# A two-layer decoder on eight cores: first B row spread by TensorE, output weights scaled by VectorE, late B/C projections in split form, query weights loaded last

### What does this kernel compute?

```python
# layer 0 mixer: d = 512 channels (4 tiles of 128), 16 states, 256 tokens
B, C = (u @ W_x)[..., R:R+16], (u @ W_x)[..., R+16:]
dt   = softplus((u @ W_x)[..., :R] @ W_dt + b_dt)
state[n] = exp(dt * A[n]) * state_before[n] + dt * u * B[n]     # along the tokens
y        = sum_n C[n] * state[n] + D * u

# layer 1 mixer: 64 heads of 64 features, 8 groups of B and C, chunks of 32 tokens
h_BC = silu(conv4(x @ in_proj_w.T))            # hidden 4096, B 8 x 128, C 8 x 128
Gm   = einsum('bcihn,bcjhn->bcijh', C_c, B_c)
M    = Gm * exp(segsum(A * dt))
y    = einsum('bcijh,bcjhp->bcihp', M, hid_c) + ... + D * hid
yg   = y * silu(gate)
out  = (norm_w * (yg * rsqrt(mean(yg * yg) + eps))) @ out_proj_w.T
```

### Which lines change?

1. Mamba: the first B row is no longer read back from DRAM. TensorE multiplies a broadcast identity column with the on-chip B/C tile and so writes row 0 to all partitions of half a PSUM bank; this product stands between the second and third of the four dt products. VectorE reads it from there. The bank belongs to the decays of row 1, so their reset and their start wait for the first drive. The 1 MB of the thought block's first weights (d1) is loaded after the B and C rows, and ScalarE waits for it at row 2, where it waited at row 0.
2. SSD: the two scalings of output weights in each step move from ScalarE to VectorE, behind the low part of z and ahead of the segment sums.
3. SSD: the B/C projections of rounds 3 to 7 use split weights. GpSimd makes the high parts in the thought block and the low parts six steps ahead of use. Each round's 4 products become 12 in split form.
4. The 4 MB of query and output weights of attention are loaded at the end of the SSD block's queue of loads, since the high parts lie in their place until then. Three waits of the thought block move to other engines.

```diff
-PIECES = (0, 1, 4, 8, 12, 16)
+PIECES = (1, 4, 8, 12, 16)
@@ stage_mamba
+        first_b = psum[:, MC // 2, TOK:2 * TOK]
@@ sync
-            sh.thought_small.load(sp, io)
-            sh.thought_up.load(sp, io)
+            sh.thought_small.load(sp, io)
...
                 sp.dma_start(c_far(j), bc_dram[MS + n, :].partition_broadcast(P)).then_inc(c_far_loaded, 16)
+            sh.thought_up.load(sp, io)
             sh.thought_down.load(sp, io)
@@ tensor
             for m in range(MC):
+                if m == MC // 2:
+                    pe.wait_ge(const_made, 3)
+                    pe.wait_ge(bc_ready, 1)
+                    pe.matmul(first_b, sh.ident[0:2 * MS, 0:1].broadcast_to([2 * MS, P]), bc[:, :], start=True, stop=True).then_inc(b_mm, 1)
                 pe.matmul(psum[:, m, 0:TOK], w_dt[:, m * P:(m + 1) * P], dt_in[:, :], start=True, stop=True).then_inc(dt_mm, 1)
@@ scalar
             for n in range(MS):
+                if n == 1:
+                    act.wait_ge(first_driven, 1)
...
-                if n == 0:
+                if n == 2:
                     sh.thought_up.wait(act)
...
-                if n < 2 * PARTED:
-                    w, piece = piece_at(n)
+                if 2 <= n < 2 + 2 * PARTED:
+                    w, piece = piece_at(n - 2)
                     act.activation(w.parts[0][:, piece], w.rest[:, piece], ACT.Copy).then_inc(first_made, 1)
@@ vector
-            v.memset(psum[:, DECAY:DECAY + 4, 0:2 * TOK:TOK], 0.0).then_inc(resets_made, 1)
+            v.memset(psum[:, DECAY:DECAY + 2, 0:2 * TOK:TOK], 0.0).then_inc(resets_made, 1)
...
-                v.wait_ge(b_loaded[0], 16)
-                link.mark(drive_by(v, 0, part))
+                v.wait_ge(b_mm, 1)
+                link.mark(drive_by(v, 0, first_b, part))
             link.wait()
+            v.memset(psum[:, decay_bank(1):decay_bank(1) + 2, 0:2 * TOK:TOK], 0.0).then_inc(first_driven, 1)
+            v.wait_ge(first_driven, 1)
@@ ahead_attention
-    late.w_q, late.w_o = late.tile("a_w_q", [P, KC, KVH, REP * HD]), late.tile("a_w_o", [P, QH, DM])
+    late.q = Ahead(sh, "attention_q", ctx)
+    late.under_q = late.q.under("s_bc_hi", [P, NB, KC * P], F32R)
+    late.w_q, late.w_o = late.q.tile("a_w_q", [P, KC, KVH, REP * HD]), late.q.tile("a_w_o", [P, QH, DM])
@@ stage_thought
+        @block.gpsimd
+        def _(pool):
+            came.wait_feat(pool)
+            sh.ssd.wait(pool)
+            for r in range(FIRST_SPLIT, SG):
+                pool.tensor_copy(sh.ssd.bc_parts[0][:, r:NB:SG, :], raw_bc[:, r:NB:SG, :]).then_inc(bc_hi_made, 1)
+            pool.wait_ge(bc_hi_made, SG - FIRST_SPLIT)
...
+                if i == 0:
+                    sh.wait_thirds(pe)
...
+            act.wait_ge(sh.rope.made, 8)
...
-            v.wait_ge(sh.rope.made, 8)
@@ stage_ssd, sync (at its end)
+            sp.wait_ge(bc_mm, NQ)
+            sh.attention_late.q.load(sp, io)
@@ stage_ssd, tensor
-                project(bc_bank(r), lambda f, c: k.w_bc[:, f * SG + r, c, :]).then_inc(bc_mm, 1)
+                if r < FIRST_SPLIT:
+                    mm = project(bc_bank(r), lambda f, c: k.w_bc[:, f * SG + r, c, :])
+                else:
+                    pe.wait_ge(x_lo_made, 1)
+                    pe.wait_ge(bc_lo_made, r - FIRST_SPLIT + 1)
+                    for f in range(2):
+                        for c in range(KC):
+                            mm = split_products(pe, bank(bc_bank(r))[:, f, :], [part[:, f * SG + r, c * P:(c + 1) * P] for part in k.bc_parts],
+                                                (x.hi[:, c, :], x.lo[:, c, :]), c == 0, c == KC - 1)
+                mm.then_inc(bc_mm, 1)
@@ stage_ssd, scalar
-                    q = (i - 1) % RING_OUT
-                    act.wait_ge(out_loaded[q], 16 * ((i - 1) // RING_OUT) + 16)
-                    for f in range(2):
-                        act.activation(w_out[:, q, f, :], w_out[:, q, f, :], ACT.Copy,
-                                       scale=k.norm_w[:, 2 * (i - 1) + f:2 * (i - 1) + f + 1]).then_inc(w_scaled, 1)
@@ stage_ssd, gpsimd
+                for r in at(i, 3 * STEPS):
+                    rows = slice(r, NB, SG)
+                    pool.tensor_tensor(k.bc_parts[1][:, rows, :], raw_bc[:, rows, :], k.bc_parts[0][:, rows, :],
+                                       ALU.subtract).then_inc(bc_lo_made, 1)
@@ stage_ssd, vector
                 if is_split(i + 1):
                     make_w_lo(v, i + 1, 1)
+                if exists(1):
+                    q = (i - 1) % RING_OUT
+                    v.wait_ge(out_loaded[q], 16 * ((i - 1) // RING_OUT) + 16)
+                    for f in range(2):
+                        v.tensor_scalar(w_out[:, q, f, :], w_out[:, q, f, :], k.norm_w[:, 2 * (i - 1) + f:2 * (i - 1) + f + 1], None,
+                                        ALU.mult).then_inc(w_scaled, 1)
                 for r in at(i, 2 * STEPS - 1):
                     segments(r)
```

More of the change, by code:

```diff
@@ L411, in stage_mamba @@
             "bc_mm", "dt_in_mm", "dt_in_ready", "bc_ready", "bc_stored"))
+        b_mm, first_driven = s("m_b_mm"), s("m_first_driven")
         dt_mm, dt_positive, abs_made, log_done, dt_ready, dtu_ready = (s("m_" + n) for n in (
@@ L457, in stage_mamba, with drive_by @@
         block = Programs()
-        def drive_by(eng, n, part=slice(0, MC)):
+        def drive_by(eng, n, row, part=slice(0, MC)):
             shape = [P, part.stop - part.start, TOK]
-            return eng.tensor_tensor(drive[:, n % SLOTS, part, :], dtu[:, part, :], b_all[:, n, :].unsqueeze(1).broadcast_to(shape),
-                                     ALU.mult)
+            return eng.tensor_tensor(drive[:, n % SLOTS, part, :], dtu[:, part, :], row.unsqueeze(1).broadcast_to(shape), ALU.mult)
         @block.sync
@@ L529, in _ @@
                     pool.wait_ge(scan_done, n - SLOTS + 1)
-                drive_by(pool, n).then_inc(drive_ready, 1)
+                drive_by(pool, n, b_all[:, n, :]).then_inc(drive_ready, 1)
                 if n - 2 in FAR:
@@ L550, in split_late @@
             pool.wait_ge(ctx_lo_made, 1)
-        sh.split_late = split_late
+        sh.split_late, sh.wait_thirds = split_late, lambda eng: eng.wait_ge(third_made, 2 * PARTED)
         @block.tensor
@@ L584, in _ @@
             for m in range(MC):
+                if m == MC // 2:
+                    pe.wait_ge(const_made, 3)
+                    pe.wait_ge(bc_ready, 1)
+                    pe.matmul(first_b, sh.ident[0:2 * MS, 0:1].broadcast_to([2 * MS, P]), bc[:, :], start=True, stop=True).then_inc(b_mm, 1)
                 pe.matmul(psum[:, m, 0:TOK], w_dt[:, m * P:(m + 1) * P], dt_in[:, :], start=True, stop=True).then_inc(dt_mm, 1)
             pe.wait_ge(diag_made, MC)
-            pe.wait_ge(bc_ready, 1)
             for m in range(MC):
@@ L885 @@
 NB = 2 * SG
+FIRST_SPLIT = 3
 NF = SI // P
 class Ahead:
-    STAGES = ("positions", "ids", "thought_small", "thought_up", "thought_down", "experts", "thought", "attention_split", "ssd_d", "ssd", "attention", "moe")
+    STAGES = ("positions", "ids", "thought_small", "thought_up", "thought_down", "experts", "thought", "attention_split", "ssd_d", "ssd", "attention", "attention_q", "moe")
     def __init__(self, sh, stage, ctx, side=None):
@@ L901, in tile, with under @@
         return self.into(self.plain(source, shape, dt), source, spread)
+    def under(self, name, shape, dt):
+        with ExitStack() as ctx:
+            return ctx.enter_context(self.nc.sbuf_tensor(name, shape, dt, side=self.side))
     def into(self, t, source, spread=False):
@@ L983, in ahead_attention @@
     late.ctx_val, late.ms = late.plain("a_ctx_val", [P, KVH, NT, HD]), late.plain("a_ms", [P, KVH, NS])
-    late.w_q, late.w_o = late.tile("a_w_q", [P, KC, KVH, REP * HD]), late.tile("a_w_o", [P, QH, DM])
+    late.q = Ahead(sh, "attention_q", ctx)
+    late.under_q = late.q.under("s_bc_hi", [P, NB, KC * P], F32R)
+    late.w_q, late.w_o = late.q.tile("a_w_q", [P, KC, KVH, REP * HD]), late.tile("a_w_o", [P, QH, DM])
     return late
@@ L993, in ahead_ssd @@
     w.neg_a = w.plain("s_neg_a", [SH, 1])
+    w.bc_parts = [sh.attention_late.under_q, w.under("s_bc_lo", [P, NB, KC * P], F32R)]
     w.w_bc = w.tile("s_w_bc", [P, NB, KC, P])
@@ L1207, in stage_thought @@
         gate, mixed = sb("f_gate", [P, NT, DM]), sb("f_mixed", [P, NT, DM])
+        sb("f_apart", [P, 128])
         thought = sb("f_thought", [P, KC])
@@ L1218, in stage_thought @@
         s = sh.sem
-        v_link = s("f_v_link")
+        v_link, bc_hi_made = s("f_v_link"), s("f_bc_hi_made")
         u_ready, sq_ready, thought_summed, pre_ready, hid_ready, dot_ready, thought_ready = (s("f_" + n) for n in (
@@ L1236, in stage_thought @@
         block = Programs()
+        raw_bc = sh.ssd.w_bc[:, :, :, :].rearrange("p b c n -> p b (c n)")
+        @block.gpsimd
[5 more added lines that the diff above has]
+            pool.wait_ge(bc_hi_made, SG - FIRST_SPLIT)
         @block.tensor
```

(4 more changed lines are left out.)

### What does the profiler show before the change?

How to read it: one execution, slowest core, us unless ns; L and a number is a source line. 1 busy time by engine, 2 the same in 40 slices (tenths; PEclk the granted TensorE clock), 3 DMA queues, 4 the chain that set the end, 5 groups by cost and what they waited for, 6 DMA issues and landing times.

```text
span 405.3 us, 6748 instructions; the slowest of 8 cores (399.1 to 405.3 us)
## 1 busy us (share of the span) xinstructions
PE 352.7 (87%) x2292; PEld 272.6 (67%) x2292; DVE 265.7 (66%) x675; ACT 267.9 (66%) x575; POOL 177.9 (44%) x158
## 2 busy tenths in 40 slices
PE   7948878889799748889998999879999799999993
PEld 6623222388678537777897887769787589977772
DVE  1679989978555647995687867745367784424212
ACT  3766975455154547757989889797537689984222
POOL 0059999919600035876549567662205431000000
PEclk9977989999855659999999999999999999999998
DMA  6498800008920015672645745633009850000000
GB/s 164 144 213 276 282 4 1 0 2 235 322 91 2 2 59 155 128 159 60 133 102 180 150 78 134 113 88 88 2 1 290 228 125 2 0 2 0 2 1 13
DMA packets 32679, 40.84 MB, mean 101 GB/s; under 512 B 20364, under 2 KB 22700, under 8 KB 31533
## 3 DMA queue, kind: packets, MB, share of 16 engines
q1 hardware_dynamic: 32645, 40.41, 38.7%
HBM read 38.09 MB, written 0.21 MB: 95 GB/s over the span
## 4 chain that ended last, share of the span: by engine, by line
PE 37%; ACT 11%; DVE 6%; issue 4%; DMA 2%; SPq 2%; POOL 1%; DVEq 0%; ACTq 0%; POOLq 0%
PE psum L1675 5%; PE psum L2248 4%; PE psum L2558 4%; PE psum L1757 3%; ACT L237 3%; PE psum L188 3%; PE psum L190 2%; PE psum L189 2%; PE psum L2576 2%; PE psum L1745 2%; PE psum L2238 2%; DVE s_acc L2011 2%; PE psum L2201 2%; PE psum L2255 1%; PE psum L244 1%
## 5 line engine op out<-in xcount | busy, mean ns | idle before, releaser
L237 ACT ACT_TABLE_LOAD x38 | 48.8, 1283 | 1.5 <-PEq L2768 0.8
L2011 DVE SCALAR_TENSOR_TENSOR s_acc<-psum,s_conv,s_acc 128x255 f32<-128x255 f32 (+2 forms) x96 | 38.8, 474 | 15.9 <-ACT s_acc L1828 15.9
L461 POOL TENSOR_TENSOR m_drive<-m_dtu,m_b_all 128x1024 f32<-128x1024 f32 x15 | 35.5, 2383 | 23.6 <-DVE m_dtu L742 23.6
L758 DVE TENSOR_TENSOR_SCAN m_state<-psum,m_drive 128x1024 f32<-128x1024 f32 x16 | 36.4, 2283 | 2.5 <-POOL m_drive L461 1.9
L608 PE MATMUL psum<-m_read,ident 128*128 128x512 f32 x52 | 27.9, 666 | 8.5 <-DVE m_read L770 8.4
L677 ACT ACTIVATE psum<-m_dt,m_a 128x255 f32<-128x255 f32 x64 | 26.7, 462 | 11.7 <-DVE m_state L758 8.5
L1757 PE MATMUL psum<-s_ring_out,s_yg 128*128 128x256 f32 x128 | 32.1, 396 | 1.3 <-DVE s_yg L2056 1.3
L1757 PEld LDWEIGHTS psum<-s_ring_out,s_yg 128*128 128x128 f32 x128 | 24.5, 198 | 4.8 <-ACT s_ring_out L1878 1.2
L1967 POOL TENSOR_TENSOR s_sq_sum<-s_sq_sum,s_sq 128x512 f32<-128x512 f32 x15 | 19.2, 1278 | 16.4 <-ACT s_sq L1884 16.3
L608 PEld LDWEIGHTS psum<-m_read,ident 128*128 128x128 f32 x52 | 9.9, 208 | 22.6 <-DVE m_read L770 13.5
L1936 POOL TENSOR_TENSOR s_d_eye<-s_d,s_eye_c 128x512 f32<-128x512 f32 x4 | 5.5, 1385 | 40.4 <-POOLq L2682 40.4
(11 more groups left out here) (385 smaller groups left out, 1044.3 us busy)
## 6 DMA issues: line engine op xcount, KB each, us to landing
s_ring_in<-in_s_w_in SPq DMA_DIRECT2D x32, 256.0 KB, 4.9
x_w_gu<-in_x_w_gu SPq DMA_DIRECT2D x1, 4224.0 KB
s_ring_out<-in_s_w_out SPq DMA_DIRECT2D x16, 256.0 KB, 5.2
x_w_dn<-in_x_w_dn SPq DMA_DIRECT2D x1, 2112.0 KB
f_d_w<-in_f_d_w SPq DMA_DIRECT2D x2, 1024.0 KB, 12.1
s_w_bc<-in_s_w_bc SPq DMA_DIRECT2D x1, 2048.0 KB, 10.4
a_w_q<-in_a_w_q SPq DMA_DIRECT2D x1, 2048.0 KB, 15.9
a_w_o<-in_a_w_o SPq DMA_DIRECT2D x1, 2048.0 KB, 21.9
```

The lines of the kernel that those rows point to most:

```text
L237: act.add_instruction(mybir.InstLoadActFuncSet(name=self.nc.get_next_instruction_name(), act_func_set_id=TABLE_OF[function]))
L461: return eng.tensor_tensor(drive[:, n % SLOTS, part, :], dtu[:, part, :], b_all[:, n, :].unsqueeze(1).broadcast_to(shape), ALU.mult)
L758: v.tensor_tensor_scan(flat(state, n % SLOTS), decay, flat(drive, n % SLOTS), 0.0, ALU.mult, ALU.add).then_inc(scan_done, 1)
L2011: ins = v.scalar_tensor_tensor(out=dst[:, f, back:SEQ], in0=bank(b)[:, f, 0:SEQ - back], scalar=k.conv[:, row, SK - 1 - back:SK - back], i ...
```

### What were the times without the change?

| | before |
|---|---|
| median of 3 runs | 406.99 us (406.54 to 407.35) |
| profiled execution | 407.06 us, span of the slowest core 405.3 us |
| spans of the 8 cores | 399.1 to 405.3 us |
| mean granted TensorE clock of the slowest core | 0.915 |
| busy: TensorE, VectorE, ScalarE, GpSimd | 352.7, 265.7, 267.9, 177.9 us |
| longest stages by the trace | Mamba 0 to about 65, SSD about 147 to 298, attention to 365, experts to the end |

### What was predicted before the run?

Bounds were the start of Mamba, where VectorE waits, and the SSD block, paced by TensorE, later by a ScalarE and VectorE loop. Terms -1.0 - 1.3 + 0.8 = -1.5, plus a little for ScalarE's freed time, gave 405.0 us, range 401.5 to 409.0.

### Did it help?

The kernel now needs 1.3% more time.

| | before | after |
|---|---|---|
| median time | 407.21 us (5 runs, 406.54 to 407.66) | 411.68 us (5 runs, 410.63 to 414.86) |
| ratio | | 1.0128, 95% interval 1.0095 to 1.0160 |
| spans of the 8 cores in the profiled execution | 399.1 to 405.3 us | 406.7 to 413.2 us |

The change made the kernel 4.5 us slower. In some executions one die ran at a lower clock than the other; those executions, and those cores in one trace of an experiment, are left out of all that follows.

The account below looks back on a forecast made before the run.

Parts of the forecast that it names:

- First B row by TensorE: Start of Mamba: a TensorE product replaces VectorE's 2.11 us wait for DRAM; first scan about 2.0 us earlier, less a small memset.
- Late d1 weights: Mamba: d1, loaded after the C rows, lands near 32 us; ScalarE's decays of row 3 come some 1 us late.
- The outcome on the other side: Whole kernel 410 us if late d1 ate the Mamba gain and VectorE's work added 0.3 us per SSD step; slower 0.24.
- Split B/C projections: SSD block: 12 split products take 1.28 us against 1.74 us plain; 0.45 us saved in about three of five rounds, -1.3 us.
- Scalings on VectorE: SSD block: VectorE gains 0.4 to 0.8 us ahead of the segment sums, ScalarE frees 0.3 us; net +0.8 us over four rounds.
- Query weights last: Query weights of attention loaded late: claimed to cost zero.

### Why was the prediction wrong?

The forecast was 405.0 us, faster, in a range of 401.5 to 409.0 us. The kernel took 411.68 us against 407.21 us, a ratio of 1.0128 (1.0095 to 1.0160). **The main cause is the late load of the thought block's first weights (d1).** With that load alone put back ahead of the B/C store, the stretch from the first scan to the last read-out of the Mamba block fell from 57.0 us to 52.3 us (52.6 us before the change), and the kernel took 406.7 us in one execution. The second cause is the SSD block, 3.1 us longer than before from its first product to its last output product.

**First B row by TensorE: right.** It was to start the first scan about 2.0 us earlier. From VectorE's copy of dt_in, just ahead of this part, to the first scan the traces have 9.1 us after on all cores, and 11.0 to 11.3 us before on six of eight. On the other two the row from DRAM came in time before as well (9.0 us), and nothing was saved.

**Late d1 weights: mechanism right, size wrong, and this is the step that turned the sign.** The prediction saw that d1 would land late and hold the decays of row 3, put the landing near 32 us and charged 1 us, so that Mamba as a whole would gain 1.0 us. On the slowest core d1 was issued at 25.46 us and landed at 40.97 us; ScalarE waited 9.47 us for it, and the fourth scan stood still for 6.78 us (5.7 us in the median of the cores, 4.2 to 7.1 us). The Mamba stretch grew by less than that stall, 4.4 us in the median. The term that failed is the landing: 32 us leaves about 9 us from an issue at 22.85 us, the end of the C rows' issue before the change. It took 15.5 us, behind 2.3 MB of broadcast B and C rows. The trace before had the price: there the other 1 MB load of this kind, issued at 22.9 us behind the same rows, took 15.2 us, so it landed at 38.1 us. The 12.1 us that the page before gives for such a load is the median of that one and of one issued at 7.0 us that took 8.9 us. Net for Mamba: -2.0 + 4.4 = +2.4 us where -1.0 was forecast. The outcome on the other side, 410 us, was to come if d1 ate the whole Mamba gain and VectorE's work added 0.3 us to every SSD step. The first half came true, and more; slower had a chance of 0.24.

**Split B/C projections: wrong sign.** They were to save 0.45 us each where TensorE paces, 1.3 us in all, and of GpSimd's part the high parts were set to zero and the low parts not priced. With d1 early and the scalings on ScalarE, the block's stretch from its first product to the last transfer that places chunk matrices ("the last placing") is 126.1 us with the split from round 3 on and 122.2 us with all projections plain. The prediction priced the product and not its operand. The first low part is a GpSimd subtraction queued behind the chunk matrices of two rounds, so TensorE waits 1.4 to 2.3 us for it; then the granted clock of the next 4 us is 0.57 to 0.68 on ten of twelve cores, and a group of eight records that takes 1.89 us took 3.11 us. With the split from round 4 on both disappear on all eight cores, and the stretch is 123.5 us. Of the 1.3 us that remain, 0.8 us lie between the third and the fourth placing, where one more low part stands ahead of chunk matrices on GpSimd. In the steady state, the last four rounds, the split costs 0.2 us instead of saving any (66.1 to 66.2 us against 65.9 us): what TensorE saves there does not shorten the round. The product itself also saved less than thought: 1.49 us from its first record to the next operation (173.60 to 175.09 us) against 1.83 us plain (170.40 to 172.23 us), so 0.34 us, and 1.36 to 1.43 against 1.72 us in the last three rounds. The kernel with four split rounds left (405.7 us, ratio 0.9979) is not faster than the one with none (405.0 us, ratio 0.9971).

**Scalings on VectorE: right in sign, a little low in size.** The forecast was 0.2 us a round, 0.8 us over four rounds, from a pair estimated at 0.4 to 0.8 us. The last four rounds, from the fourth to the eighth placing, take 67.3 to 67.4 us in all three kernels that scale on VectorE and 65.9 to 66.2 us in the five that scale on ScalarE; with the same split it is 1.2 us more, 0.3 us a round. With the split from round 4, moving the scalings to VectorE lengthened the stretch to the last placing by 1.4 us and the one to the last output product by 1.1 us. On core 0 of the changed kernel the ten pairs beside which GpSimd was idle took 0.60 to 0.61 us each, and the six others 1.07 to 2.43 us. VectorE's own timeline in the changed kernel, core 0:

```profile
221.21 2.43 DVE L2113 TENSOR_SCALAR s_ring_out<-s_ring_out,s_norm_w 128x256 f32<-128x256 f32 x2
...
255.01 0.60 DVE L2113 TENSOR_SCALAR s_ring_out<-s_ring_out,s_norm_w 128x256 f32<-128x256 f32 x2
```

and GpSimd's at the same times, with its idle gap in brackets:

```profile
219.45 1.29 POOL L2017 TENSOR_TENSOR s_bc_lo<-s_w_bc,s_bc_hi 128x512 fp32r<-128x512 f32 x1
220.69 1.51 POOL L1980 TENSOR_TENSOR s_minus<-s_never_c,s_acum 128x512 f32<-128x512 f32 x1
222.16 1.33 POOL L1995 TENSOR_TENSOR s_comp<-s_seg 128x512 f32<-128x512 f32 x1
...
255.93 1.29 POOL L1995 TENSOR_TENSOR s_comp<-s_seg 128x512 f32<-128x512 f32 x1 [1.38 <-ACT s_seg L1892]
```

The pair at 221.21 us falls on three GpSimd operations back to back, the one at 255.01 us wholly into the gap. The trace agrees with the Trainium skill, "SBUF — State Buffer", section "Who interferes with whom": tensor_scalar can enter a mode in which VectorE takes the port pair that it shares with GpSimd, and then one of the two waits for a whole instruction of the other. The two scalings at 221.21 us took 1.14 and 1.37 us, those in the gap 0.34 us each; that they ran in this mode is not shown.

With the split from round 3, however, the whole block is not longer with the scalings on VectorE: 148.9 and 149.0 us to the last output product, against 149.3 and 149.5 us with them on ScalarE. They still cost their 1.2 us in the last four rounds, but up to the fourth placing these kernels take 57.8 to 57.9 us, and those with ScalarE scaling 59.8 to 60.0 us. Of the difference about 1.5 us lie between the second and the third placing and 0.7 us between the third and the fourth. In the two kernels with VectorE scaling the wait for the first low part is shorter (2.0 us at most, 1.0 us in the median) and the clock fell after it on one core of eight in each (to 0.64 and 0.59). So more was lost at and behind the first split round, and it hid what the scalings gave back. Putting them back on ScalarE alone gave 413.9 us, no gain. The first split round is cheap beside scalings on VectorE: with d1 early and the scalings on VectorE, starting the split at round 4 shortened the stretch to the last placing by only 0.3 us (125.2 to 124.9 us). So of the 3.2 us by which the changed kernel's SSD block is longer up to the last placing, 1.4 us lie in the last four rounds, 1.2 us of them the scalings. The other 1.8 us lie ahead of them, where scalings, low parts and the first split round overlap; how they share it was not taken apart. The scalings with all projections plain were not measured.

**Query weights last: right.** From the last output product to the issue of the last store it is 106.5 us before and after.

**Not foreseen:** from the issue of the B/C weight load to the first SSD product the trace is 1.0 us shorter (54.3 us against 55.3 us), and 54.0 to 54.5 us in every other kernel that has the moved waits of the thought block and the late query weights. Which of these does it was not tried.

The parts add up: -2.0 (first row) + 4.4 (d1) - 1.0 (thought block) + 3.1 (SSD) = +4.5 us, and 411.68 - 407.21 = 4.47 us. The fit is partly luck. Without the late d1, and with the scalings and projections as they were, what is left takes 405.0 us, ratio 0.9971 (0.9946 to 0.9996), which is about 1.2 us faster; its stretches, -2.0 (first row), -0.3 (Mamba), -1.3 (thought block) and +0.2 us (SSD), would give more than 3 us. The median core of the kernel before took 403.4 us in its trace and 401.9 us over 27 other executions, so a sum of differences between single traces is good to 1 or 2 us. The 4.3 to 4.7 us of d1 are above that, and they show on every core: the Mamba stretch is 55.2 to 58.4 us in the two kernels with the late load and 51.9 to 52.7 us in all others.

### What carries over to other kernels?

When a load moves back in a queue, price it by the bytes that now stand ahead of it and by a load that was issued at that time, not by a median over loads of the same kind, and look at what stands behind its wait in the waiting engine's program: here a side job's weights, 15.5 us on their way, held the decays of the main loop. When a product is made cheaper by preparing its operand on another engine, follow the first use, where that engine may still be busy with its start-up work; a short hole on TensorE can cost nearly its length again in clock (here 2.19 us of waiting, then two groups of products that took 4.17 instead of 2.49 us). A cost that the chain of waits shows is on the path of that kernel, and may be worth nothing when undone alone, if a second one lies beside it. The distance between landmarks of steady rounds, which varies less from core to core here than the whole block, still shows it where the total hides it.

### What did the runs show of the hardware?

- After 4 us in which TensorE was busy for 1.38 us, the granted clock of the following 4 us was 0.57, and it was back at 1.00 in the 4 us behind (core 1, split from round 3, scalings on ScalarE, d1 early). In the same place with 3.29 of 4 us busy it stayed at 1.00 (split from round 4).
- The pair of 128x256 float32 tensor_scalar on VectorE took 0.60 to 2.43 us: 0.60 to 0.61 us where GpSimd was idle, 1.07 us or more where it worked (changed kernel, core 0). On ScalarE one of them took 0.49 to 0.52 us, each of the 32 on every core.
- A 1 MB load took 8.9 us from issue to landing when issued at 7.0 us, 15.2 us when issued at 22.9 us (both before, core 0), and 15.5 us when issued at 25.5 us behind the broadcast rows (after, core 4). Over the eight cores it is 8.6 to 9.5, 14.3 to 16.0 and 13.9 to 16.1 us.
- A float32 projection of 4 products of 256 columns took 1.72 to 1.83 us to the next product, and its split form of 12 products 1.36 to 1.62 us at the full granted clock.
